# Two gathers fewer in each graph layer, and a new order of the node tiles

## The diff under test

Tile 24 gets one slot for two and tile 6 five for six, which makes 117 slots for 119. The order begins with tile 24, and the pairs that stand next to each other are others: (22, 23) for (23, 24) and (21, 22), and (4, 5) for (5, 6). The places of the tiles in the ring follow from both tables: in layers 1 to 3 tile 0 lay in ring rows 0 to 14 and now lies in rows 12 to 26.

```diff
-TILES_WITH = [26, 25, 21, 16, 11, 7, 4, 2, 1, 1, 1, 1, 1, 1, 1]
+TILES_WITH = [26, 24, 21, 16, 11, 6, 4, 2, 1, 1, 1, 1, 1, 1, 1]
 SLOTS = [sum(t < n for n in TILES_WITH) for t in range(NT)]
 TOTAL = sum(SLOTS)
-ORDER = [23, 24, 21, 22, 19, 20, 17, 18, 16, 14, 15, 12, 13, 11, 9, 10, 7, 8, 5, 6, 4, 0, 1, 2, 3, 25]
+ORDER = [24, 22, 23, 21, 19, 20, 17, 18, 16, 14, 15, 12, 13, 11, 9, 10, 7, 8, 6, 4, 5, 0, 1, 2, 3, 25]
```

## What the kernel has to compute

```python
h = relu(layernorm(x)); x = x + L0(h)   # mean of the neighbours, two products, relu
h = relu(layernorm(x)); x = x + L1(h)   # graph attention, 8 heads of 64
h = relu(layernorm(x)); x = x + L2(h)   # graph attention, 4 heads of 128, elu
h = relu(layernorm(x)); x = x + L3(h)   # graph attention, 1 head of 512
# attention, for one head:
#   Wh = h @ W;  e = leaky_relu(src[:, None] + dst[None, :], 0.2)
#   e = where(adj > 0, e, -9e15);  out = softmax(e, axis=1) @ Wh
```

## Where the time went without the edit

| | before |
|---|---|
| median of three runs | 1108.11 us |
| the profiled execution | 1107.89 us, span 1105.8 us |
| PE / DVE / ACT / POOL busy | 851.0 / 775.1 / 427.1 / 640.7 us |
| gathers (L1143, POOL) | 476, 504.2 us busy |
| idle time of POOL ahead of gathers | 270.7 us, of it 120.6 us until the store of the table T |
| granted TensorE clock, mean | 0.906 |

### Its profile

One profiled execution on the slowest core, in us unless ns is written; L12 is line 12 of the kernel. 1 busy time (PEld: TensorE's weight loads), 2 busy tenths in 40 slices (PEclk: granted clock), 3 DMA queues, 4 the chain that ended last, 5 costly groups with the idle time before them and its releaser, 6 DMA issues. The chain is left out here.

```text
span 1105.8 us, 11275 instructions
## 1 busy us (share of the span) xinstructions
PE 851.0 (77%) x2786; PEld 471.9 (43%) x2786; DVE 775.1 (70%) x2327; ACT 427.1 (39%) x1277; POOL 640.7 (58%) x636
## 2 busy tenths in 40 slices
PE   0889969999918847867999989577899946886462
PEld 0344434433306635744666546344444533332121
DVE  3899976953348849927789996287888925776490
ACT  3677968111104423523554424165554531110000
POOL 5003501576777776517777730477777227777785
PEclk9989989999969988998999999788899958998677
DMA  9998997948888887727888741478778337777754
GB/s 358 411 395 309 380 414 243 321 109 265 275 275 275 280 245 264 214 96 223 243 239 245 227 148 39 133 211 240 232 225 218 115 62 237 203 203 196 202 181 164
DMA packets 87599, 257.49 MB, mean 233 GB/s; under 512 B 18694, under 2 KB 22182, under 8 KB 83433
## 3 DMA queue, kind: packets, MB, share of 16 engines
q0 software_dynamic: 46896, 157.18, 49.1%
q1 hardware_dynamic: 33116, 85.89, 21.1%
q10 hardware_dynamic: 7516, 13.63, 3.4%
HBM read 209.81 MB, written 53.66 MB: 238 GB/s over the span
## 5 line engine op out<-in xcount | busy, mean ns | idle before, releaser
L1143 POOL DMA_INDIRECT arena<-T,arena x476 | 504.2, 1059 | 270.7 <-DMA T<-arena 120.6
L771 PE MATMUL psum<-arena,misc 128*128 128x512 f32 x408 | 211.4, 641 | 36.2 <-DVE arena L1520 28.9
L747 PE MATMUL psum<-arena 128*128 128x264 f32 (+1 forms) x832 | 210.8, 398 | 16.9 <-ACT arena L866 16.9
L747 PEld LDWEIGHTS psum<-arena 128*128 128x128 f32 (+1 forms) x832 | 157.9, 194 | 83.3 <-ACT arena L866 35.5
L670 PE MATMUL psum<-misc,arena 128*128 128x128 f32 (+1 forms) x520 | 85.8, 290 | 117.1 <-ACT arena L850 71.6
L1520 DVE TENSOR_TENSOR arena<-arena 128x512 f32<-128x512 f32 x238 | 157.4, 689 | 1.2
L670 PEld LDWEIGHTS psum<-misc,arena 128*128 128x128 f32 (+1 forms) x520 | 65.5, 149 | 159.5 <-ACT arena L850 84.8
L850 ACT ACTIVATE arena<-arena 128x512 f32<-128x512 f32 x104 | 85.4, 822 | 102.0 <-DVE arena L1398 59.6
L771 PEld LDWEIGHTS psum<-arena,misc 128*128 128x128 f32 x408 | 77.4, 204 | 108.1 <-issue 71.8
L819 PE MATMUL psum<-arena 128*128 128x512 f32 (+1 forms) x208 | 107.5, 665 | 19.2 <-ACT arena L863 19.2
L1307 DVE FIND_INDEX8 arena<-arena 128x8 uint32<-128x674 f16 x130 | 108.8, 854 | 0.0
(11 more groups left out here) (143 smaller groups left out, 981.1 us busy)
## 6 DMA issues: line engine op xcount, KB each, us to landing
arena<-in_adj SPq DMA_DIRECT2D x25, 1663.5 KB, 12.5
T<-arena SPq DMA_DIRECT2D x75, 260.0 KB, 4.0
arena<-T,arena POOLq DMA_INDIRECT x476, 4.2
T<-arena ACTq DMA_DIRECT2D x25, 256.0 KB, 9.6
XV<-in_x SPq DMA_DIRECT2D x1, 6400.0 KB, 29.7
XV<-arena ACTq DMA_DIRECT2D x25, 256.0 KB, 4.0
PW<-arena POOLq DMA_DIRECT2D x5, 1024.0 KB, 27.5
arena<-in_x SPq DMA_DIRECT2D x1, 3072.0 KB, 18.7
```

What stands on the lines that cost most here:

```text
L747: last = e.matmul(p_wh[0:n, a, :], ht[:, k, 0:n], WL[l][:, k, a, :], start=k == 0, stop=k == 3)
L771: e.matmul(p_num[s % 3].rearrange("p (a o) -> p a o", a=2), ident, halves(GB[:, BASE[l, s] + of[n][0], :])[:, :, 0:HALF], start=n == 0, st ...
L1143: e.indirect_dma_start(GB[:, BASE[l, s] + k, 0:ROW], None, dr["T"][l], bass.IndirectOffsetOnAxis(ap=(IDP if l else IDX)[:, t, k:k + 1], ax ...
```

## Measured

Change in run time: +0.52%.

The change made the kernel slightly slower. Ten runs of the changed kernel gave a median of 1110.49 us (1107.42 to 1112.93), ten runs of the kernel before 1104.99 us (1099.97 to 1108.14); the ratio is 1.0052, with a 95% interval from 1.0037 to 1.0068. The profiled execution after took 1110.34 us with a span of 1108.5 us, against 1107.89 and 1105.8 us before.

The account below looks back on a forecast made before the run. The prediction took the row of gathers on GpSimd to bound the kernel; two fewer a layer save 2.7 us in layers 0, 2 and 3 and 2.0 us in layer 1, 10.1 us in all, giving 1098 us (1091 to 1105 us).

Parts of the forecast that it names:

- The sum: Whole kernel: 3 x 2.7 us for layers 0, 2 and 3 plus 2.0 us for layer 1, 10.1 us saved.
- the last five tiles are unchanged and only start earlier: Layers 0 and 2: the last five tiles, with 38 of the gathers, just start earlier, so each layer gains 2.7 us.
- 17 softmax groups before and after: Each layer: pairs are regrouped but the ring's arithmetic keeps 17 groups, so the new order does little more.
- 2.7 us of gain in layer 0: Layer 0: two gathers fewer at 1.34 us each should save the same 2.7 us as in the last layer.
- 2.0 us for layer 1: Layer 1, VectorE full near the end: tile 24's gather saves 1.3 us, tile 6's weighting 0.69 us.
- The rival named: GpSimd stops about 3 us a layer at ring-row reuse, VectorE holds layer 1: about 1109 us; no separate chance given.
- the dense path: Nodes don't fit and the dense path runs: called unlikely, a Poisson estimate giving 3022 nodes for 3072 places.

## Afterwards

### Why the prediction was wrong

Forecast were 1098 us, a range of 1091 to 1105 us and a chance of 0.73 of a gain. The sum took 10.1 us off 1108.11 us, the median of the three runs known then. Measured were 1110.49 us against 1104.99 us before, slower by 0.5%.

**The main cause.** With 117 gathers a layer (slots of the tiles) the tiles take other places in the ring of 32 rows. Tiles 2 and 3 now lie one behind the other, so they share their softmax instructions, and VectorE waits for the gathers of both before it goes on with the rows of tile 1 that it already has: 7.36 us in layer 2 and 3.46 us in layer 1. With the two tiles apart again and all else as in the change, the kernel took 1101.63 us, 8.9 us less. With only that wait put into the kernel before, it took 1114.95 us, against 1104.81 us for the kernel before in runs made beside it. **The second cause.** Six gathers of a tile's own rows (XV) in place of five stand behind tile 0's in layer 0, and GpSimd stops for 14.51 us on a buffer, with tile 1's gathers behind. Moved by one tile, that gave 1106.3 us, 4.2 us less. With both undone the kernel took 1093.76 us, 1.1% faster than before.

**The step that failed** is the one that said the last five tiles are unchanged and only start earlier, and with it that the regrouped pairs don't matter since there are 17 softmax groups before and after. The count of groups was right and said nothing. It also could have warned: the list of new pairs that goes with the change, (22, 23) and (4, 5) for three old ones, gives 18 groups, and only the pair (2, 3), which the list leaves out, makes them 17. What counts is which tiles a group joins and what VectorE could be doing while it waits for the second. The order 0, 1, 2, 3, 25 was the same, but the pair (2, 3) was new, and it stands where the layer's end hangs on VectorE and the gathers are slower than the weighting. The data for this were all in the source: the places follow from the slot counts, and so do the rounds of XV, which the forecast didn't look at. For that reason its 2.7 us of gain in layer 0 failed too: the layer took 3.2 us more.

**The worth of a gather was about right.** The forecast gave 2.7 us for layers 0, 2 and 3 and 2.0 us for layer 1, 10.1 us in all, at 1.34 us a gather. With both costs undone the layers were shorter than before by 1.7, 2.3, 5.1 and 2.7 us, 11.8 us, and the median fell by 11.0 us (1104.81 to 1093.76; 7.6 to 16.2 us by the interval of its four runs). Part of this may be the order: against the kernel with the new order and the old counts, the layers were shorter by -0.9, 2.2, 7.7 and 2.5 us, and of the 7.7 us a store that landed late makes 5.4. So layers 1 to 3 bear the forecast out, and layer 0, put at 2.7 us, does not clearly. In the changed kernel itself layer 3, where GpSimd has no stop over 0.31 us, gained 2.2 us. That layer also joins tiles 2 and 3, with a stop of 7.18 us of VectorE, and it costs nothing there: layer 3 took 191.2 us with the two tiles apart, and as much with them joined and only the XV gather moved. The writes of the output stand behind the gathers in GpSimd's row and set the end. The split over the layers is less sure than the sum, as layer 0 took 241.6 us in the changed kernel and 245.1 us in the one with tiles 2 and 3 apart, whose layer 0 is the same.

**The rival named was the wrong one.** It had GpSimd stop because ring rows are used again sooner. The changed kernel has one such stop longer than the usual gap, 0.92 us in layer 1, and the new places were kept in the kernel that took 1093.76 us. With tiles 2 and 3 apart GpSimd does stop there in layer 2, for 2.10, 0.76 and 1.13 us, about the 3 us a layer that the rival named, but that kernel is 8.9 us faster than the changed one. That VectorE and not the gathers sets the end at that point would explain it, but no run shows it by itself; the same program with the XV gather moved has one such stop of 1.28 us, and its layer 2 took 197.6 us for 200.9 us. The other branch, the dense path, did not come.

The gathers' rows in the timeline are short (0.95 us), while the page of the profile puts 4.2 us between issue and landing. A tile is ready when its rows land, and the wait at tile 2 ended 5.2 us after the start of the last gather of tile 3 (861.17 to 866.33). The Trainium skill, "Perfetto Trace Analysis", section "DMA Instruction — SWDGE (GPSIMD)", says that the profiled end of such an instruction is when the descriptors are written, not when the data have moved; by that, the trace agrees.

### What to carry to other kernels

When sizes feed rules that group, place or spread work, print what the rules give before and after, and compare the groups and rounds, not their number. Joining two tiles in one instruction saves a few short instructions and makes the first wait for the second's data; in the program of VectorE here it also held up the ready work behind it, so look for it where that engine sets the end. Where a row of issues holds both urgent gathers and ones that wait for a buffer, count the buffers against the longest run of the latter.

### What the runs showed of the hardware

Many gathers take longer on GpSimd while VectorE works on rows. The timeline of GpSimd after, in layer 3, first with VectorE idle (1027.56 to 1039.39 us), then with its 13 blends of L1598 running (1049.83 to 1060.04 us):

```profile
1036.89 0.95 POOL L1143 DMA_INDIRECT arena<-T,arena  x1 [0.30 <-issue]
1038.15 0.95 POOL L1143 DMA_INDIRECT arena<-T,arena  x1 [0.30 <-issue]
...
1056.44 1.27 POOL L1143 DMA_INDIRECT arena<-T,arena  x1 [0.30 <-DVE arena L1598]
1058.02 1.27 POOL L1143 DMA_INDIRECT arena<-T,arena  x1 [0.30 <-DVE arena L1598]
```

That is 0.95 us against 1.27 us. The Trainium skill, "GPSIMD Engine Reference", section "8. Key points", says that GpSimd shares its SBUF interfaces with VectorE and contends with instructions that have two SBUF inputs. The blend has two (the gathered row and the sum). By that, the trace agrees in part. Of 86 gathers of the trace that ran with VectorE idle, one took over 1.1 us; of 29 with blends running for at least four fifths of their time, about half did (0.95 to 1.28 us), and so did about half of 39 with the weightings of L1520 running, which have two inputs too (0.95 to 1.48 us). But in layer 2, under ten weightings in a row (849.29 to 855.60 us), the gathers that started at 851.11, 852.36 and 853.62 us took 0.95 us each. What tells the two kinds apart wasn't tried.

The last store of the table in layer 2 took 7.4 us in the traces of two kernels where it took 2.0 us in those of the other six. The chain of waits of the kernel with the new counts and the old order (start us, us, what):

```profile
910.67 1.87 PE psum L758 x8
912.84 0.32 SPq L613
913.20 7.37 DMA T<-arena
920.72 0.70 issue
921.42 0.95 POOL arena L1143
```

and of the kernel with both costs undone:

```profile
889.65 1.87 PE psum L759 x8
891.82 0.32 SPq L614
892.18 2.01 DMA T<-arena
894.34 0.70 issue
895.04 0.95 POOL arena L1144
```

The other kernel with the late store is the one with the new order and the old counts (7.39 us). In both late cases, and in none of the other six, the DMA record of the stretch of the store has one packet of the queue that loads instructions. Whether it is the cause, and whether every run of these two kernels has it, wasn't tried; nor was whether it goes with the chip, as these two ran on another chip than the kernels with one or both costs undone and the one with the wait alone. It delays the start of layer 3 by 5.4 us.
